# Bias gathers on GpSimd, row statistics on VectorE, and shared buffers in a three-branch layer on one Trainium2 core

## The chip, the core and the metric

The kernel runs on one core of one Trainium2 chip. The core has TensorE (PE), VectorE (DVE), ScalarE (ACT), GpSimd (POOL) and SyncE (SP), which here only issues DMAs. Each engine works through its own instructions in order and meets the others at semaphores. The metric is the time of one execution on the device in microseconds (us); lower is better.

## The reference

The input is x, 8 sequences of 1024 tokens with 256 channels, so 8192 tokens. Every branch works on the normalised rows xn.

```python
xn = (x - mean) / sqrt(var + 1e-5)
# branch 1: RMS norm, 256 -> 512, causal convolution (4 taps), state recurrence
#           with 16 states per channel, 512 -> 256
h  = xn * rsqrt(mean(xn*xn) + 1e-6) * norm_w
u  = conv(h @ Win + b_in) + conv_b
hc = hc @ A[d] + u_t * B[d];  y = hc . C[d]        # per channel d, over 1024 steps
a  = y @ Wout + b_out + xn
# branch 2: 16 experts (256 x 256), the best 2 per token, and 2 shared experts
s  = softmax(xn @ centroids.T + expert_biases)
f  = xn + sum_top2 s_e * (xn @ Wr[e].T + br[e]) + (xn @ (Ws[0]+Ws[1]).T + bs[0]+bs[1]) / 2
out = x + a + f
```

## The kernel before

The program is a row of four blocks; each engine leaves a block only when all have reached its end.

**First stage, `phase1` (0 to about 259 us).** 64 tiles of 128 tokens in 16 groups of R = 4. Per tile, ACT normalises the rows into `XN` (L315, ring of 4 groups), PE transposes them (L374) and forms the shared-expert and score product `psS` (L382) and the 512-wide projection `psU` (L389). ACT copies `psU` to `U` (L330). DVE adds the residual and picks the two best experts. POOL has two tasks. `stats(g)` (L263 to L284) makes the row scale, the offset and the RMS scale of a group from the variances, with eight small operations, two of them powers. `scatter(g)` (L286 to L292) sends the rows of a group to the regions of their experts in DRAM with 8 indirect DMAs. POOL's order is `stats(g + 2)`, `scatter(g - 1)`. The four tiles of a group can only be normalised into `XN` when the scatters of the group four before have landed. At the end SP and ACT store 16 zero tiles behind the last rows of the experts, DVE makes the table `TAB` (where each of the 144 expert tiles begins and which expert it has), and POOL finishes its scatters.

**Second stage, `powers_and_experts` (263 to 848 us).** Two tasks are woven together. The experts' task has NX = 144 tiles of 128 gathered rows: SP loads the tile into `XE` (L799, ring RX = 6), PE transposes it (`turn`, L1031), ACT copies it to `XTE`, PE multiplies it with the expert's weights `W` (`product`, L1043), DVE adds the bias to it in `YE` (L1016, ring RY = 3), SP stores `YE` (L812). The bias row of the tile's expert is loaded by SP into the same `YE` slot beforehand, spread over 128 partitions (`bias`, L807); the slot's last store must have landed. The powers' task computes powers of the state matrices: a "level" is 32 matmuls (L1064, L1068), after which ACT and DVE copy results, DVE spreads one operand (`Dm`) and POOL the other (`DT`, L875). There are two streams z = 0, 1 and NH = 8 bodies h of 22 pieces; the function `slots` sets the order for every engine: a piece of the powers, then a tile of the experts, 18 tiles in a body. Bodies 1 to 6 are a loop, bodies 0 and 7 are written out. SP's order for tile u is: load `XE` of tile u + RX - 1, store `YE` of tile u, load the bias of tile u + RY - 1, then the stores of the powers that became due:

```python
def tile(u):
    load(h, u + RX - 1)
    store(h, u)
    bias(h, u + RY - 1)
```

PE's order for tile u is the transposes of tile u + 1 and then the product of tile u. `load` and `bias` first read their tile's entry of `TAB` into a register (L796, L804).

**Third stage, `recurrence` (851 to about 1105 us)**, applies the recurrence. **Fourth stage, `phase3` (1105 to 1277 us)**: POOL gathers two expert results for each token (L1581), PE projects with Wout, DVE adds everything, SP stores.

Of the kernel before, what the change touches and what calls it, by code (L numbers as in the profile page):

```python
# [15 lines left out]
F32 = mybir.dt.float32  # L16
BF16 = mybir.dt.bfloat16
U32 = mybir.dt.uint32
# [41 lines left out]
def phase1(nc, t, s_passed, U, route, BZ, partial, rows, table, offsets):  # L60
# [3 lines left out]
    with ctx:  # L64
# [15 lines left out]
        WSraw = sb("WSraw", [P, KD, NSH, D])  # L80
        WIN = sb("WIN", [P, KD, DIN])
        normw = sb("normw", [P, KD])
        ebias = sb("ebias", [P, NE])
        shift_c = sb("shift_c", [P, NSH + 1, D])
        const = sb("const", [P, D])
        ident = sb("ident", [P, P])
# [3 lines left out]
        iota = sb("iota", [P, NE])  # L90
        down = sb("down", [P, 1])
        tileno = sb("tileno", [NE, NX])
        mhalf = sb("mhalf", [P, R])
        epsln = sb("epsln", [P, R])
        epsrms = sb("epsrms", [P, R])
        zero = sb("zero1", [P, D])
        X = sb("X", [P, RX, R, D])
        bn = sb("bn", [P, R, 6])
        mv = sb("mv", [P, 2, R, 2])
        veps = sb("veps", [P, R])  # L100
        msq = sb("msq", [P, R])
        msqe = sb("msqe", [P, R])
        vrms = sb("vrms", [P, R])
        rstd = sb("rstd", [P, 2, R])
        neg = sb("neg", [P, R])
        nmean = sb("nmean", [P, 2, R])
        rrms = sb("rrms", [P, 3, R])
        XN = sb("XN", [P, RN, R, D])
        XT = sb("XT", [P, 2, KD, P])
        acc = sb("acc", [P, RA, R, D])  # L110
# [21 lines left out]
        ended = sb("ended", [NE, 2, NX], BF16)  # L132
        own_ = sb("own_", [1, 4, NX])
        ATc = sb("ATc", [P, PG4, NST, NST])
        step_c = sb("step_c", [P, PG4, NST, NST])
# [16 lines left out]
        psB = pb("psBZ", [P, P])  # L152
# [9 lines left out]
        s_rstd = sem("p1_scale_and_offset")  # L162
# [33 lines left out]
        NCONST = 11  # L196
# [17 lines left out]
        def _(sp):  # L214
# [8 lines left out]
            for dst, src in ((normw[:], t["normw"]), (WS[:, :, D:D + NE], t["cT"]), (ident[:], t["ident"]),  # L223
                             (shift_c[:, 0:NSH, :], t["bs"]), (shift_c[:, NSH, :], t["b_out"]), (ebias[:], t["ebias"]),
                             (iota[:], t["iota"]), (before[:], t["before"]), (down[:], t["down"]), (nxt[:, 0, :], t["region"]),
                             (tileno[:], t["tileno"])):
# [30 lines left out]
        def _(pool):  # L257
            nc.gpsimd.memset(zero[:], 0.0).then_inc(s_z, 1)
            nc.gpsimd.memset(epsln[:], 1e-5)
            nc.gpsimd.memset(epsrms[:], 1e-6)  # L260
# [3 lines left out]
            def stats(g):  # L264
                b = 1 + 6 * g
                tt = nc.gpsimd.tensor_tensor
                pool.wait_ge(s_mv, R * (g + 1))
                if g >= 2:
                    pool.wait_ge(s_xn, R * (g - 1))
                tt(veps[:], mv[:, g % 2, :, 1], epsln[:], ALU.add).then_inc(s_pool, 1)  # L270
                tt(neg[:], zero[:, 0:R], mv[:, g % 2, :, 0], ALU.subtract).then_inc(s_pool, 1)
                pool.wait_ge(s_pool, b + 1)
                tt(rstd[:, g % 2, :], veps[:], mhalf[:], ALU.pow).then_inc(s_pool, 1)
                pool.wait_ge(s_pool, b + 3)
                tt(nmean[:, g % 2, :], neg[:], rstd[:, g % 2, :], ALU.mult).then_inc(s_rstd, 1)
                tt(msq[:], rstd[:, g % 2, :], rstd[:, g % 2, :], ALU.mult).then_inc(s_pool, 1)
                pool.wait_ge(s_pool, b + 4)
                tt(msqe[:], msq[:], mv[:, g % 2, :, 1], ALU.mult).then_inc(s_pool, 1)
                pool.wait_ge(s_pool, b + 5)
                tt(vrms[:], msqe[:], epsrms[:], ALU.add).then_inc(s_pool, 1)  # L280
                pool.wait_ge(s_pool, b + 6)
                if g >= 3:
                    pool.wait_ge(s_U, R * (g - 2))
                tt(rrms[:, g % 3, :], vrms[:], mhalf[:], ALU.pow).then_inc(s_rrms, 1)  # L284
# [8 lines left out]

            stats(0)
            stats(1)
            for g in range(NGR):
                if g + 2 < NGR:
                    stats(g + 2)
                if g >= 1:
                    scatter(g - 1)  # L300
# [5 lines left out]
        def _(act):  # L306
            for dst, src in ((WIN[:], t["win"]), (WSraw[:], t["ws"])):
                act.dma_start(dst, src).then_inc(s_w, 16)
# [1473 lines left out]
```

## Time and profile before

| | |
|---|---|
| Time, median of 3 runs | 1273.7 us (1272.98 to 1274.77) |
| Profiled execution | 1279.39 us, its span 1277.5 us |
| Busy PE, DVE, POOL, ACT over the span | 1005.1, 607.2, 545.7, 469.2 us |
| PE busy, 14 to 238 us | 197.0 of 224 us, granted clock 0.97 |
| PE busy, 283 to 848 us | 435.1 of 565 us, granted clock 0.85 |
| POOL busy, 14 to 238 us, 1105 to 1277 us | 168.0 of 224 us, 126.8 of 172 us |

The span is the time from the first to the last instruction of the profiled execution. Busy times hold no waits. The granted clock is the mean share of TensorE's full speed that was granted: 1.00 is 2.4 GHz, 0.50 is 1.2 GHz, and means between are mixtures of the two. "Idle before" in a row is the time for which the engine stood still just ahead of these instructions, and the name behind the arrow is what ended it. A row that ends in SPq is the issue of a DMA by SyncE; its duration is that of the issue, not of the transfer.

### The profile page before, as it was taken

How to read it: one execution, taken by the hardware profiler on the slowest of the kernel's cores; microseconds unless marked ns; L12 is line 12 of the kernel's file. 1: busy time of each engine (PE TensorE's matmuls, PEld its weight loads, DVE VectorE, ACT ScalarE, POOL GpSimd, SP SyncE). 2: the span in 40 equal slices, each digit the busy share in tenths (PEclk: the TensorE clock that was granted, in tenths of full speed). 3: DMA queues.
4: the chain of work that ended last, by engine and by line, in shares of the span. 5: the costliest groups of instructions: out<-in, count | busy, mean ns of one | idle time of the engine just before them, and what ended most of it. 6: DMA issues, size and time to landing. Idle time of an engine off the chain costs nothing. (4 is left out here: it accounts for less than half of the span.)

```text
span 1277.5 us, 28583 instructions
## 1 busy us (share of the span) xinstructions
PE 1005.1 (79%) x7692; PEld 733.6 (57%) x7693; DVE 607.2 (48%) x1801; ACT 469.2 (37%) x1407; POOL 545.7 (43%) x577
## 2 busy tenths in 40 slices
PE   5888889428787787767778786845899999798887
PEld 3445445216665565545556565634577777587776
DVE  4776565525534344443434435430445454455554
ACT  5778788302221121211112121211233333276664
POOL 3688878713120202112020211214365665477776
PEclk9999999759797897979779687975799999799999
DMA  6344543554545444544445445465456563277776
GB/s 222 108 141 156 157 137 128 200 196 120 184 120 146 120 140 133 126 149 118 144 120 138 133 126 157 137 165 133 123 128 167 121 168 95 71 214 200 202 205 178
DMA packets 195917, 189.36 MB, mean 148 GB/s; under 512 B 70437, under 2 KB 170293, under 8 KB 195509
## 3 DMA queue, kind: packets, MB, share of 16 engines
q1 hardware_dynamic: 181812, 148.56, 41.6%
q0 software_dynamic: 12288, 33.57, 8.9%
q10 hardware_dynamic: 1728, 6.29, 1.3%
q8 instruction: 27, 0.44, 0.2%
q14 instruction: 62, 0.50, 0.1%
HBM read 109.70 MB, written 78.65 MB: 147 GB/s over the span
## 5 line engine op out<-in xcount | busy, mean ns | idle before, releaser
L1043 PE MATMUL psYE<-W,XTE 128*128 x576 | 191.8, 463 | 94.9 <-DVE YE L1016 81.2
L1016 DVE TENSOR_TENSOR YE<-psYE,YE 128x256 f32<-128x256 f32 x144 | 61.0, 424 | 318.0 <-DMA YE<-in_br 310.7
L1043 PEld LDWEIGHTS psYE<-W,XTE 128*128 128x128 f32 x576 | 115.3, 222 | 137.6 <-issue 124.8
L875 POOL TENSOR_TENSOR DT<-XR,own 128x512 f32<-128x512 f32 x80 | 84.9, 1061 | 191.4 <-ACT XR L911 191.4
L290 POOL DMA_INDIRECT rows<-XN,posu x128 | 127.9, 999 | 37.5 <-issue 36.6
L1581 POOL DMA_INDIRECT G<-results,pos x128 | 126.6, 989 | 39.6 <-issue 38.7
L1612 PE MATMUL psO<-WO,YT 128*128 128x256 f32 x512 | 124.5, 387 | 17.0 <-DVE O L1675 14.1
L909 ACT ACTIVATE XR<-psA 128x64 f32<-128x64 f32 x96 | 21.4, 223 | 306.1 <-PE psB L1068 306.1
L875 POOL TENSOR_TENSOR DT<-A1T,own 128x512 f32<-128x512 f32 x16 | 17.0, 1063 | 267.7 <-DVE Dsq L1007 222.4
L389 PE MATMUL psU<-WIN,XT 128*128 128x512 f32 x256 | 124.3, 609 | 0.0
L330 ACT ACTIVATE U<-psU,rrms 64x256 f32<-64x256 f32 x256 | 119.3, 466 | 10.5 <-PE psU L389 7.9
L1612 PEld LDWEIGHTS psO<-WO,YT 128*128 128x128 f32 x512 | 93.1, 192 | 32.8 <-issue 15.1
L931 ACT ACTIVATE XTE<-psXE 128x256 f32<-128x256 f32 x144 | 55.4, 384 | 148.5 <-PE psXE L1031 147.7
L1064 PEld LDWEIGHTS psA<-XR,Dm 128*64 128x64 f32 x1536 | 62.4, 157 | 66.3 <-issue 44.4
L1423 PE MATMUL psM<-TM,US 64*128 64x80 f32 x1024 | 78.0, 298 | 25.6 <-DMA TM<-responses 15.8
L1064 PE MATMUL psA<-XR,Dm 128*64 128x64 f32 (+1 forms) x1536 | 77.1, 252 | 25.9 <-DVE Dm L875 25.9
L1031 PE MATMUL psXE<-identE,XE 128*128 128x128 f32 x288 | 68.6, 325 | 35.9 <-DMA XE<-rows 35.9
L382 PE MATMUL psS<-WS,XT 128*128 128x272 f32 x256 | 75.7, 420 | 25.7 <-ACT XT L322 23.3
L1675 DVE SCALAR_TENSOR_TENSOR O<-G,PG,O 128x256 f32<-128x256 f32 x128 | 62.2, 486 | 61.7 <-DMA G<-results,pos 50.2
L1637 ACT ACTIVATE YT<-psY,BT 128x128 f32<-128x128 f32 x248 | 70.7, 368 | 55.5 <-PE psY L1601 53.4
L1368 DVE TENSOR_TENSOR HX<-psSc,HX 128x480 f32<-128x480 f32 (+1 forms) x64 | 36.0, 562 | 109.3 <-PE psSc L1443 109.3
L1423 PEld LDWEIGHTS psM<-TM,US 64*128 64x128 f32 x1024 | 68.4, 205 | 31.8 <-issue 16.1
(183 smaller groups left out, 1764.3 us busy)
## 6 DMA issues: line engine op xcount, KB each, us to landing
XE<-rows SPq DMA_DIRECT2D x144, 128.0 KB, 2.4
YE<-in_br SPq DMA_DIRECT2D x144, 128.0 KB, 3.3
results<-YE SPq DMA_DIRECT2D x144, 128.0 KB, 2.2
DL<-stash_d SPq DMA_DIRECT2D x16, 1024.0 KB, 5.6
stash_d<-Dsq SPq DMA_DIRECT2D x48, 256.0 KB, 3.3
X<-in_x SPq DMA_DIRECT2D x16, 512.0 KB, 5.2
partial<-acc SPq DMA_DIRECT2D x16, 512.0 KB, 3.3
TM<-responses SPq DMA_DIRECT2D x32, 256.0 KB, 6.3
```

Source lines behind the costliest of these rows:

```text
L290: nc.gpsimd.indirect_dma_start(out=rows[:, :], out_offset=bass.IndirectOffsetOnAxis(ap=posu[:, g % RN, r, k:k + 1], axis=0), in_=XN[:, g % ...
L330: last = nc.scalar.activation(U[e * T:(e + 1) * T, 2 * i + h, :], psU[q][h * T:(h + 1) * T, e * D:(e + 1) * D], ACT.Copy, scale=rrms[h * T ...
L382: last = nc.tensor.matmul(psS[i % 2][:, 0:D + NE], XT[:, i % 2, k, :], WS[:, k, :], start=(k == 0), stop=(k == KD - 1))
L389: last = nc.tensor.matmul(psU[i % 2][:], XT[:, i % 2, k, :], WIN[:, k, :], start=(k == 0), stop=(k == KD - 1))
L875: return eng.tensor_tensor(out.rearrange("p j (c s) -> p j c s", c=CG), compact.unsqueeze(2).to_broadcast([P, GB, CG, NST]), own[:].unsque ...
L1031: last = nc.tensor.transpose(psX[q][:, k, :], XE[:, r, k * P:(k + 1) * P], ident[:])
L1043: last = nc.tensor.matmul(psY[q][:], XTE[:, q, k, :], W[:, k, bass.ds(col, D)], start=(k == 0), stop=(k == KD - 1))
L1064: nc.tensor.matmul(psA[z][c, j, 0:2 * (lo + m) + NST], Dm[z][:, j, c], XR[z][:, j, T - m - lo:T + NST + m + lo], start=True, stop=True)
L1423: last = nc.tensor.matmul(psM[j % 2][:, e, i * MW:(i + 1) * MW], US[half, j, i, :], TM[half, q, j, i, :], start=True, stop=True, skip_grou ...
L1581: nc.gpsimd.indirect_dma_start(out=G[:, r, k, :], out_offset=None, in_=results[:, :], in_offset=bass.IndirectOffsetOnAxis(ap=pos[:, k, i:i ...
L1612: last = nc.tensor.matmul(psO[q][:, 0:D], YT[:, q, j, :], WO[:, j, :], start=(j == 0), stop=(j == KI - 1))
L1637: last = nc.scalar.activation(YT[:, q, j, :], psY[q][:, j, :], ACT.Identity, bias=BT[:, 1, j, at(T + 1 - i)])
```

## The change

Five things are changed.

1. In the second stage the bias rows are no longer loaded by SP. POOL gathers each with an indirect DMA (`br`, one index per partition from the new table `EB`), four tiles ahead (`LEAD`), between its spreads. POOL's bodies are all written out. The rings change from 6 `XE` and 3 `YE` buffers to 3 `XE` and 6 `YE`.
2. In the first stage, POOL's `stats` shrinks to `scales`: one power over both scales and one product. The additions, a reciprocal and the products that led to them are now made on DVE (`variances`, `mean_squares`), using mean(xn*xn) = var / (var + 1e-5). DVE does them in the first step of the group before, and the moments of group g + 2 start one step later than they did.
3. The first stage's `X`, `WIN`, `acc`, `WSraw` and a scratch tile now lie in the expert weights' buffer `W`. ACT loads `W` at the end of the first stage (each half once its old contents are no longer needed, ahead of the zero tiles) instead of at the start of the second.
4. `ident`, `own` and `iota` are loaded once and shared by the blocks.
5. ACT normalises tile i + 4 after `projected(i)` instead of before it.

```diff
-    RX, RY = 6, 3
-    W = sb("W", [P, KD, NE * D])
+    RX, RY = 3, 6
...
-            for u in range(RY - 1):
-                bias(0, u)
...
                     store(h, u)
-                    if not isinstance(h, int) or TPB * h + u + RY - 1 < NX:
-                        bias(h, u + RY - 1)
...
         @block.gpsimd
         def _(pool):
-            pool.wait_ge(s_c, 16 * NCONST)
+            def bias(i):
+
+                if i >= RY:
+                    pool.wait_ge(s_st[i % RY], 16 * (i // RY))
+                nc.gpsimd.indirect_dma_start(
+                    out=YE[:, i % RY, :], out_offset=None, in_=t["br"],
+                    in_offset=bass.IndirectOffsetOnAxis(ap=EB[:, i:i + 1], axis=0)).then_inc(s_b[i % RY], 16)
+
+            for i in range(LEAD):
+                bias(i)
...
-                slots(power, lambda u: None)
-
-            bodies(pool, body)
+                def tile(u):
+                    if TPB * h + u + LEAD < NX:
+                        bias(TPB * h + u + LEAD)
+                slots(power, tile)
...
+            def scales(g):
+
+                pool.wait_ge(s_var, 4 * (g + 1))
+                if g >= 3:
+                    pool.wait_ge(s_U, R * (g - 2))
+                nc.gpsimd.tensor_tensor(scale[:, g % 3, :, :], both[:, g % 2, :, :], mhalf[:], ALU.pow).then_inc(s_rrms, 1)
+                pool.wait_ge(s_rrms, g + 1)
                 if g >= 2:
                     pool.wait_ge(s_xn, R * (g - 1))
...
+                nc.gpsimd.tensor_tensor(nmean[:, g % 2, :], neg[:, g % 2, :], scale[:, g % 3, 0, :], ALU.mult).then_inc(s_rstd, 1)
...
             exponents(NGR - 1)
+            act.wait_ge(s_acc, NT)
+            act.dma_start(W[:, 0, :], t["wr"][:, 0, :]).then_inc(s_wr, 16)
+            for b in range(RA):
+                act.wait_ge(s_st[b], 16 * (NGR // RA))
+            act.dma_start(W[:, 1, :], t["wr"][:, 1, :]).then_inc(s_wr, 16)
...
+            def variances(g):
+
+                dve.wait_ge(s_mv, R * (g + 1))
+                if g >= 2:
+                    dve.wait_ge(s_rrms, g - 1)
+                var = mv[:, g % 2, :, 1]
+                nc.vector.tensor_scalar(both[:, g % 2, 0, :], var, 1e-5, None, ALU.add).then_inc(s_var, 1)
+                nc.vector.tensor_scalar(neg[:, g % 2, :], mv[:, g % 2, :, 0], -1.0, None, ALU.mult)
+                dve.wait_ge(s_var, 4 * g + 1)
+                nc.vector.reciprocal(inverse[:], both[:, g % 2, 0, :]).then_inc(s_var, 1)
+
+            def mean_squares(g):
+
+                dve.wait_ge(s_var, 4 * g + 2)
+                tt(scaled[:], mv[:, g % 2, :, 1], inverse[:], ALU.mult).then_inc(s_var, 1)
+                dve.wait_ge(s_var, 4 * g + 3)
+                nc.vector.tensor_scalar(both[:, g % 2, 1, :], scaled[:], 1e-6, None, ALU.add).then_inc(s_var, 1)
```

SyncE's queue in the second stage, one tile of a written-out body: before, the bias load and its read of the table, the load of `XE` and its read, the store.

```order
L804 TENSOR_LOAD TAB
L804 ISA x2
L807 REGISTER_ALU
L807 DMA YE<-in_br 128x256
L796 TENSOR_LOAD TAB
L796 ISA x2
L799 ISA
L799 DMA XE<-rows 128x256
L812 DMA results<-YE 128x256
```

The same tile on the same engine in the changed kernel:

```order
L817 TENSOR_LOAD TAB
L817 ISA x2
L820 ISA
L820 DMA XE<-rows 128x256
L825 DMA results<-YE 128x256
```

One of three transfers per tile, and one of two reads of the table, has left SyncE.

GpSimd from the start of the second stage, before: two spreads of `A1T`, ten of `XR`, then the loop, which begins alike.

```order
L879 UNCONDITIONAL_BRANCH
L875 TENSOR_TENSOR DT<-A1T,own 128x512 x2
L875 TENSOR_TENSOR DT<-XR,own 128x512 x10
L744 UNCONDITIONAL_BRANCH
L744 ISA
```

The same place in the changed kernel:

```order
L888 UNCONDITIONAL_BRANCH
L894 DMA YE<-in_br,EB 128x256 x4
L884 TENSOR_TENSOR DT<-A1T,own 128x512 x2
L894 DMA YE<-in_br,EB 128x256
L884 TENSOR_TENSOR DT<-XR,own 128x512
L894 DMA YE<-in_br,EB 128x256
L884 TENSOR_TENSOR DT<-XR,own 128x512
```

Four gathers now stand ahead of the first spread, and one between any two spreads of the levels.

VectorE in the first stage, the first step of a group, before:

```order
L436 TENSOR_TENSOR X<-X,const 128x1024
L444 TENSOR_TENSOR acc<-psS,X 128x256
L445 TENSOR_TENSOR sc<-psS,ebias 128x16
L426 BN_STATS bn<-X 128x6
L449 MAX sc<-sc 128x8
L432 BN_AGGR mv<-bn 128x2
L453 MAX_INDEX idx<-sc 128x8
```

The same step in the changed kernel, where `X` and `acc` are parts of `W` and print under that name:

```order
L444 TENSOR_TENSOR W<-W,const 128x1024
L452 TENSOR_TENSOR W<-psS,W 128x256
L453 TENSOR_TENSOR sc<-psS,ebias 128x16
L457 MAX sc<-sc 128x8
L422 BN_AGGR mv<-bn 128x2
L461 MAX_INDEX idx<-sc 128x8
L430 TENSOR_SCALAR both<-mv 128x4
L431 TENSOR_SCALAR neg<-mv 128x4
L433 RECIPROCAL inverse<-both 128x4
L438 TENSOR_TENSOR scaled<-mv,inverse 128x4
L440 TENSOR_SCALAR both<-scaled 128x4
```

The moments (`BN_STATS`) of two groups ahead have left this step for the next one, and five small operations stand at its end.

## Rows read from the trace of the kernel before

**Rows 1.** Stretches view, second stage: engines busy, granted clock, DMA share, GB/s.

```profile
283.00:848.00 565.00, 435.05 (x4505) 325.77 (x4504) 250.85 (x678) 109.34 (x478) 99.47 (x94) 0.85 0.48 137
```

**Rows 2.** Page's groups of instructions, engines of the tile pipeline.

```profile
L1043 PE MATMUL psYE<-W,XTE 128*128 x576 | 191.8, 463 | 94.9 <-DVE YE L1016 81.2
...
L1016 DVE TENSOR_TENSOR YE<-psYE,YE 128x256 f32<-128x256 f32 x144 | 61.0, 424 | 318.0 <-DMA YE<-in_br 310.7
...
L1031 PE MATMUL psXE<-identE,XE 128*128 128x128 f32 x288 | 68.6, 325 | 35.9 <-DMA XE<-rows 35.9
```

**Rows 3.** Timeline of SyncE's queue in a looped body.

```profile
437.47 0.36 SPq L812 DMA_DIRECT2D results<-YE  x1
438.74 0.34 SPq L807 DMA_DIRECT2D YE<-in_br  x1
439.98 0.33 SPq L799 DMA_DIRECT2D XE<-rows  x1
440.58 0.36 SPq L812 DMA_DIRECT2D results<-YE  x1
```

**Rows 4.** Timeline of GpSimd: starts of two consecutive looped bodies.

```profile
485.10 1.07 POOL L875 TENSOR_TENSOR DT<-A1T,own 128x512 f32<-128x512 f32 x1 [32.10 <-DVE Dsq L1007]
...
559.96 1.07 POOL L875 TENSOR_TENSOR DT<-A1T,own 128x512 f32<-128x512 f32 x1 [32.55 <-DVE Dsq L1007]
```

**Rows 5.** Timeline of SyncE's queue where the loop turns back.

```profile
493.79 0.92 SPq L836 DMA_DIRECT2D stash_d<-Dsq  x2
498.76 0.36 SPq L799 DMA_DIRECT2D XE<-rows  x1
```

**Rows 6.** Timeline of TensorE: one piece at full clock, second stage.

```profile
354.69 0.68 PE L1064 MATMUL psA<-XR,Dm 128*64 128x64 f32 x16
...
355.77 0.44 PE L1031 MATMUL psXE<-identE,XE 128*128 128x128 f32 x2
356.27 1.13 PE L1043 MATMUL psYE<-W,XTE 128*128 x4
357.33 0.69 PE L1064 MATMUL psA<-XR,Dm 128*64 128x64 f32 x16
```

**Rows 7.** Page's DMA issues of the second stage: KB, median us to landing.

```profile
XE<-rows SPq DMA_DIRECT2D x144, 128.0 KB, 2.4
YE<-in_br SPq DMA_DIRECT2D x144, 128.0 KB, 3.3
```

**Rows 8.** Timeline of GpSimd, first stage: scatters and one group's statistics.

```profile
43.79 1.19 POOL L290 DMA_INDIRECT rows<-XN,posu  x1 [0.20 <-issue]
...
53.94 0.97 POOL L290 DMA_INDIRECT rows<-XN,posu  x1 [0.30 <-issue]
...
56.09 1.03 POOL L273 TENSOR_TENSOR rstd<-veps,mhalf 128x4 f32<-128x4 f32 x1
...
59.55 1.04 POOL L290 DMA_INDIRECT rows<-XN,posu  x1 [0.19 <-issue]
...
257.63 0.96 POOL L290 DMA_INDIRECT rows<-XN,posu  x1 [0.30 <-issue]
```

**Rows 9.** Groups by line in the first stage: ScalarE's row normalisation.

```profile
L315 ACT ACTIVATE XN<-X,nmean,rstd 128x256 f32<-128x256 f32 x60 | 36.0, 600 | 30.1 <-DMA rows<-XN,posu 26.3 <-POOL nmean L275 2.5
```

**Rows 10.** Timeline of TensorE in the first stage: two consecutive token tiles.

```profile
21.18 1.08 PE L382 MATMUL psS<-WS,XT 128*128 128x272 f32 x4
...
24.04 1.08 PE L382 MATMUL psS<-WS,XT 128*128 128x272 f32 x4
```

**Rows 11.** Timeline at the hand-over: second stage's first issue, first level product.

```profile
263.24 0.35 SPq L780 DMA_DIRECT2D Cv<-in_C  x1
...
283.12 1.12 PE L1064 MATMUL psA<-XR,Dm 128*64 128x64 f32 x16
```

**Rows 12.** Page's groups of instructions: GpSimd's spreads and final gathers.

```profile
L875 POOL TENSOR_TENSOR DT<-XR,own 128x512 f32<-128x512 f32 x80 | 84.9, 1061 | 191.4 <-ACT XR L911 191.4
...
L1581 POOL DMA_INDIRECT G<-results,pos x128 | 126.6, 989 | 39.6 <-issue 38.7
```

More of the change, by code:

```diff
@@ L57, in wait_apart, with phase1 @@
     eng.sem_inc(passed, 1)
-def phase1(nc, t, s_passed, U, route, BZ, partial, rows, table, offsets):
+def phase1(nc, t, s_passed, s_wr, U, W, EB, ident, own, iota, route, BZ, partial, rows, table, offsets):
     ctx = ExitStack()
@@ L306, in _ @@
         def _(act):
[L307 removed]
+            for dst, src in ((WIN, t["win"]), (WSraw, t["ws"])):
                 act.dma_start(dst, src).then_inc(s_w, 16)
@@ L561, in _ @@
                 mean_var(0, r)
+            variances(0)
+            mean_squares(0)
             nc.vector.memset(mask[:, 0:2, :], 0.0)
@@ L585, in _ @@
             dve.wait_ge(s_prep, 1)
+            variances(1)
+            mean_squares(1)
             def step(g, r):
@@ L590, in step @@
                 summed(g, r)
-                if g + 2 < NGR:
+                ahead = g + 2 < NGR
+                if ahead and r == 1:
+                    moments(g + 2, 0)
+                    moments(g + 2, 1)
+                if ahead and r >= 2:
                     moments(g + 2, r)
                 top(g, r)
-                if g + 2 < NGR:
-                    mean_var(g + 2, r)
+                if ahead and r == 2:
+                    mean_var(g + 2, 0)
+                    mean_var(g + 2, 1)
+                if ahead and r == 3:
+                    mean_var(g + 2, 2)
+                if 1 <= g < NGR - 1 and r == 0:
+                    mean_var(g + 1, 3)
                 experts(g, r)
+                if 1 <= g < NGR - 1 and r == 0:
+                    variances(g + 1)
+                    mean_squares(g + 1)
                 if g >= 1:
@@ L662, in _, with powers_and_experts @@
             stepped(nc.vector.tensor_tensor(shift[:], shift2[:, 0, :], shift2[:, 1, :], ALU.subtract))
-def powers_and_experts(nc, t, s_passed, route, BZ, QC, rows, results, table, offsets, stash_d, stash_y, stash_q):
+def powers_and_experts(nc, t, s_passed, s_wr, W, EB, ident, own, iota, route, BZ, QC, rows, results, table, offsets, stash_d, stash_y, stash_q):
     ctx = ExitStack()
@@ L777, in _ @@
         def _(sp):
-            for dst, src in ((Cv[:], t["C"]), (own[:], t["own"]), (ident[:], t["ident"]),
-                             (iota[:], t["iota"])):
-                sp.dma_start(dst, src).then_inc(s_c, 16)
+            sp.dma_start(Cv[:], t["C"]).then_inc(s_c, 16)
             def matrices(h, z):
@@ L892, in power @@
                         spread(nc.gpsimd, DT[z][:], XR[z][:, :, T:T + NST]).then_inc(s_dt[z], 1)
-                slots(power, lambda u: None)
-            bodies(pool, body)
+                def tile(u):
+                    if TPB * h + u + LEAD < NX:
+                        bias(TPB * h + u + LEAD)
+                slots(power, tile)
+            for h in range(NH):
+                body(h)
         @block.scalar
         def _(act):
-            act.wait_ge(s_c, 16 * NCONST)
-            for k in range(KD):
-                act.dma_start(W[:, k, :], t["wr"][:, k, :]).then_inc(s_w, 16)
             act.wait_ge(s_clear, 4)
@@ L1101, in _, with recurrence @@
             bodies(pe, body)
-def recurrence(nc, t, s_passed, U, POSF, TOPV, QC, PG, FX, BT, table, offsets, heads, stash_d, stash_y, stash_q, posd):
+def recurrence(nc, t, s_passed, ident, own, U, POSF, TOPV, QC, PG, FX, BT, table, offsets, heads, stash_d, stash_y, stash_q, posd):
     ctx = ExitStack()
@@ L1131, in recurrence @@
         Yc = sb("Yc", [P, 2, GB, T])
-        own = sb("ownR", [P, CG])
         KC = sb("KC", [P, KI, 2])
@@ L1488, in _, with phase3 @@
             bodies(pe, body)
-def phase3(nc, t, s_passed, U, PG, FX, BT, partial, results, out):
+def phase3(nc, t, s_passed, ident, U, PG, FX, BT, partial, results, out):
     ctx = ExitStack()
```

136 lines of the change are left out of this document (50 added, 86 removed).

## The prediction

> **What bounds the kernel now.** I read the stretches first, to see where the time lies; then the groups, for waits; then, for each long stretch, the timeline of the queue that nobody waits for by name.
>
> The second stage is 565 us long and TensorE is busy for 435 of them, at a mean clock of 0.85 [rows 1]. VectorE's bias addition waited 310.7 us for the bias transfer, and TensorE's expert product 81.2 us for that addition. The transposes waited for `XE` only at the start (35.9 us in all), since six buffers keep the rows ahead [rows 2]. It looks like slow bias transfers in a ring of three. The queue shows something else: SyncE issues store, bias and row load every 440.58 - 437.47 = 3.11 us without a gap that a wait would leave [rows 3]. 18 tiles make 56.0 us. Consecutive looped bodies are 559.96 - 485.10 = 74.9 us apart [rows 4]. When the loop turns back, SyncE's next load comes 4.05 us after the end of its last issue, where 0.9 us are usual behind an issue: 3.15 us [rows 3, 5]. This leaves 15.7 us for the 20 other transfers of a body, 0.8 us each. So SyncE's issuing is the bound of a looped body, and the bias wait is its symptom.
>
> In the first stage GpSimd is the bound. Its first scatter starts at 43.79, its last at 257.63. One group's statistics put 59.55 - 53.94 = 5.61 us between two scatters; 127 intervals and 12 statistics (groups 4 to 15) fill the time exactly if a scatter takes 1.27 us and the statistics 4.33 us [rows 8]. ScalarE waited 26.3 us for scattered `XN` buffers [rows 9], while TensorE can do a tile in 24.04 - 21.18 = 2.86 us [rows 10], 11.4 us for a group against GpSimd's 8 x 1.27 + 4.33 = 14.5.
>
> **Second stage, the bias on GpSimd.** SyncE loses the bias: load to store stays 0.60 us, and store to load should cost what store to bias does, 1.27 us, as both read the table and wait [rows 3]. That is 1.87 us a tile, 18 x 1.87 + 15.7 + 3.15 = 52.5 us a body. SyncE is then no longer the bound. The bias is gathered four tiles ahead, so VectorE shouldn't wait for it. GpSimd has, in a level's piece, a spread of 1.06 us and a gather of 0.99 + 0.30 [rows 12], 2.35 us; a piece takes TensorE 357.33 - 354.69 = 2.64 us at full clock [rows 6]. It fits, narrowly.
>
> What is late next is the row load, because its ring is now three deep. SyncE loads tile i + 2 only behind the store of tile i - 1, which waits for the addition i - 1. TensorE transposes tile i + 2 ahead of product i + 1. So there is a loop of two tiles: product ends; addition with its wake-up 0.52 [rows 2]; store issued 0.10 later; load 1.27 later [rows 3]; landed 2.4 later [rows 7]; wake-up 0.05; transposes 0.50 and product 1.06 [rows 6]. Sum 5.90 us for two tiles, 2.95 a tile, above TensorE's 2.64. The 20 other transfers stand in the same queue between store and load, and each of the two interleaved chains meets about half of them, 7.8 us. A body is then 9 x 5.90 + 7.8 + 3.15 = 64.1 us. Transposes and product are longer at the low clock: the mean 0.85 means 30% of the time at 1.2 GHz [rows 1], and I take 1.3 us more for 0.3 x 9 steps, 3.5 us. **67.6 us** against 74.9, for six looped bodies -43.8 us. The two written-out bodies have 565 - 6 x 74.9 = 115.6 us together; they never pay the turn back and their register work is short, so the same sum without 3.15, and with a little less per issue, gives 61 each against 57.8: +6.4. Second stage: **-37 us**, with bounds. If the clock stays full and the waits fall into each other, 62 us a looped body: -77. If the two written-out bodies and the turn cost more, 71: -15.
>
> **The hand-over.** The first level's product came 283.12 - 263.24 = 19.9 us after the stage's first issue [rows 11], because row loads queued behind `W`. With `W` loaded before, SyncE needs five small issues of 0.4 to 0.5, then two row loads of at most 1.27 us each [rows 3]: 4.7, landed 2.4 us later [rows 7]. GpSimd's four gathers take 4 x 1.29 = 5.2 us ahead of its first spread and are hidden by that. A first product at the low clock, 2 x 1.06 [rows 6], puts the first level at about 9.3: **-10.6 us**. `W` now competes with the zero tiles and the last 16 scatters of the first stage, and ScalarE's zero tiles queue behind it. GpSimd's own last scatters cover nearly all; I take +1, between 0 and the whole 10.6.
>
> **First stage.** GpSimd keeps a power over 8 instead of 4 columns and one product. The power of 4 columns took 1.03 us [rows 8], and no row shows one of 8: it costs between 1.03 and 2.06. With product, gaps and some blocking the statistics take 1.6 to 3.5 us; I take 2.5, nearer the double power, as the power is far dearer than other small operations and so seems to pay by column. Scatter 0 starts about 2.3 us later, since the scales of group 3 stand ahead of it and their variances now come in the next group's first step. 43.8 + 2.3 + 127 x 1.27 + 12 x 2.5 = 237.4 against 257.6: **-20 us**, bounds -31 and -8. VectorE's five additional small operations, about 1 us a group, lie in the shadow of a group of at least 12.6 us. TensorE's side would end at about 203 and leave 16 scatters, 20 us: 223 is the floor. So -31 is possible and no more.
>
> **The rest.** The third stage's SyncE queue is two issues shorter, about 0.4 us each: -0.5. The fourth is bound by 128 gathers of 0.99 + 0.30 us, which wait for nothing [rows 12]: 0. The reordering on ScalarE is counted as 0; where normalisation must wait for scatters, it no longer holds up the projection's copies.
>
> **Sum** on the profiled execution's time: 1279.4 - 37 - 10.6 + 1 - 20 - 0.5 = 1212.3. The median of the runs is 0.45% below that execution, so 1212.3 x 1273.7 / 1279.4 = **1207 us**.
>
> **A rule against this change.** GpSimd's indirect DMAs issued here took 0.99 us in the mean, in the fourth stage beside a VectorE of additions [rows 12], and 1.19 at the first scatter beside other work [rows 8]. The Trainium skill (SBUF — State Buffer, "Who interferes with whom") says that VectorE's two-port copies lock GpSimd out of the port it needs to write descriptors, so that such a DMA waits for the end of the copy. VectorE's copies in a level read PSUM, so by that rule few would lock. The row would leave the sum as it is; the rule carried through every gather would lead to the second rival.
>
> **The rivals.**
> 1. The rows come in time. If load and landing take 0.6 us less than I count, TensorE's own work of 435 / 8 = 54 us bounds a body [rows 1]: second stage about 440 us, total 1279.4 - 125 - 30 = 1124, or 1120 in the median. Speaks for it: SyncE would have time (52.5). Against: the load is behind the addition in one queue, and half of the other transfers too. With the clock alone at full, 1185. Both together 20%, nearer 1185.
> 2. GpSimd becomes late. If a gather beside VectorE takes twice its 0.99 us, a level's piece takes 1.06 + 1.98 + 0.30 = 3.34 us on GpSimd, 0.39 more than 2.95, in ten pieces of eight bodies: +32, 1239 us. Speaks for it the narrow 2.35 against 2.64; against it, that a spread is needed only two pieces later. 13%.
> 3. It becomes slower: the ring of three meets slow landings. 72 times 0.1 us more landing is 7.2 us; at 0.92 us more than 2.4, 3.3 us, all of the gain is gone. The bias rows landed in 3.3 us in the same queue [rows 7], all 128 partitions from one DRAM row, which the row loads don't do. At 3.7 us the kernel takes 1300. Now transfers are fewer on this queue, so 8%.
> 4. The new sharing helps only outside of the second stage (a third limit there): 1244. 4%.
>
> **How the numbers follow.** My own case, 1185 to 1230, has 55%. The range for 8 in 10 goes from 1150 (into rival 1) to 1245 (into rival 2 and 4). Faster by over 0.2% (about what a measurement of this kernel can tell from no change) 0.90, within 0.02, slower 0.08.
>
> **What would show it.** Right: VectorE's wait for the bias transfer nearly gone; TensorE's transposes waiting for `XE`, some 0.3 us a tile and 3 to 5 us at each turn back; SyncE with gaps before its stores; looped bodies of 66 to 69 us; the last scatter near 237; first level about 9 us after the stage's first issue. Wrong: bodies near 55 us, or GpSimd named by the waits of the levels' products; a `scales` power of 1 us (then the first stage gains 30), or ScalarE and VectorE named by GpSimd's waits (then it gains less).

## The result: slower by 4%, where 5% faster was forecast

The changed kernel takes 1326.3 us (median of 4 runs, 1322.57 to 1328.94) against 1274.2 of the kernel before beside it: ratio 1.041, 95% interval [1.038, 1.043]. The forecast was 1207, range 1150 to 1245. It is missed by 119 us, on the wrong side of no change.

Where the 47.1 us between the two profiled spans (1277.5 and 1324.6) lie, by the same events in both traces:

| stretch | before | after | difference | forecast |
|---|---|---|---|---|
| start to the second stage's first issue | 263.24 | 294.38 | **+31.1** | -20, +1 |
| from there to the first level's product | 19.88 | 9.90 | **-10.0** | -10.6 |
| from there to the third stage's first issue | 568.4 | 598.2 | **+29.8** | -37 |
| from there to the end | 426.0 | 422.2 | **-3.8** | -0.5 |

Only the hand-over came as forecast. Here it is in the timeline of the changed kernel: the last scatter, the stage's first issue, GpSimd's first gather, the row loads, GpSimd's first spread and the first level's product (columns: start, duration, engine, line; it answers to [rows 11]).

```profile
288.19 0.96 POOL L274 DMA_INDIRECT rows<-XN,posu  x1 [0.30 <-issue]
...
294.38 0.35 SPq L801 DMA_DIRECT2D Cv<-in_C  x1
...
295.12 0.99 POOL L894 DMA_INDIRECT YE<-in_br,EB  x1 [5.96 <-POOLq L64]
...
297.39 2.56 SPq L820 DMA_DIRECT2D XE<-rows  x3
...
301.27 2.07 POOL L884 TENSOR_TENSOR DT<-A1T,own 128x512 f32<-128x512 f32 x2
...
304.28 1.12 PE L1083 MATMUL psA<-XR,Dm 128*64 128x64 f32 x16
```

**Second stage after.** The page's groups that answer to [rows 2], with the gather that replaces SyncE's bias load, and the landing of the row loads that answers to [rows 7]:

```profile
L1062 PE MATMUL psYE<-W,XTE 128*128 x576 | 198.0, 475 | 61.8 <-ACT XTE L951 46.9
L894 POOL DMA_INDIRECT YE<-in_br,EB x144 | 144.9, 1006 | 167.9 <-DMA results<-YE 144.8
...
L1036 DVE TENSOR_TENSOR YE<-psYE,YE 128x256 f32<-128x256 f32 x144 | 60.9, 423 | 214.8 <-PE psYE L1062 214.6
L1050 PE MATMUL psXE<-ident,XE 128*128 128x128 f32 x288 | 71.2, 336 | 108.1 <-DMA XE<-rows 107.4
...
XE<-rows SPq DMA_DIRECT2D x144, 128.0 KB, 2.6
```

VectorE's wait for the bias is gone from its row, as forecast. In its place TensorE's transposes wait 107.4 us for `XE`: 26.7 of them at the hand-over and 80.7 between the levels, where they had no such wait before (the 35.9 of [rows 2] lie all at the start). The product waits 46.9 us for what the page calls ScalarE's `XTE`. TensorE is busy for 451 us of the stage's 598 at a mean clock of 0.84; columns as in [rows 1]:

```profile
304.28:902.44 598.16, 451.05 (x4505) 341.75 (x4504) 261.83 (x679) 110.83 (x478) 238.16 (x234) 0.84 0.48 131
```

The six looped bodies, by GpSimd's first spread in body 1 and in body 7 as in [rows 4]; first before:

```profile
340.40 1.06 POOL L875 TENSOR_TENSOR DT<-A1T,own 128x512 f32<-128x512 f32 x1 [28.83 <-DVE Dsq L1007]
...
783.38 1.07 POOL L875 TENSOR_TENSOR DT<-A1T,own 128x512 f32<-128x512 f32 x1 [31.99 <-DVE Dsq L1007]
```

then after:

```profile
372.95 1.06 POOL L884 TENSOR_TENSOR DT<-A1T,own 128x512 f32<-128x512 f32 x1 [3.10 <-issue]
...
828.18 1.07 POOL L884 TENSOR_TENSOR DT<-A1T,own 128x512 f32<-128x512 f32 x1 [4.31 <-issue]
```

A looped body takes 75.9 us in the mean after and 73.8 before (the 74.9 of [rows 4] is one pair), where 67.6 was forecast. Six of them make 12 us of the 29.8. The written-out bodies 0 and 7 make the other 18: together 125.4 us before and 143.0 after, from the first level's product to body 1 and from body 7 to the third stage's first issue. One turn of the loop of two tiles, from product to product, in the timeline of the changed kernel:

```profile
480.66 1.13 PE L1062 MATMUL psYE<-W,XTE 128*128 x4 [0.62 <-ACT XTE L951]
...
481.92 0.43 DVE L1036 TENSOR_TENSOR YE<-psYE,YE 128x256 f32<-128x256 f32 x1 [1.57 <-PE psYE L1062]
...
482.58 0.36 SPq L825 DMA_DIRECT2D results<-YE  x1
...
483.84 0.33 SPq L820 DMA_DIRECT2D XE<-rows  x1
...
486.08 0.44 PE L1050 MATMUL psXE<-ident,XE 128*128 128x128 f32 x2
...
487.09 0.48 PE L1062 MATMUL psYE<-W,XTE 128*128 x1 [0.58 <-ACT XTE L951]
```

Product to the addition's end 1.69 us, store issued 0.23 later, load 1.26 after the store, transposes 2.24 after the load, product 1.01 after the transposes: 6.43 us, where the forecast had 5.90. Only the last step is far off. [rows 6] had 0.50 us from transposes to product (start to start), in a piece that waited for nothing. In the whole stage the transposes waited for rows 62 times, and the product then started 1.15 us behind them in the mean.

**First stage after.** One turn around the engines, in the timeline of the changed kernel: VectorE's last variance, GpSimd's power and offset, ScalarE's first normalisation and its copy `XT`, TensorE's product; and behind that the constant's addition and the last variance of the next group, on VectorE, with GpSimd's next power:

```profile
226.56 0.17 DVE L440 TENSOR_SCALAR both<-scaled 128x4 f32<-128x4 f32 x1
...
226.81 1.67 POOL L264 TENSOR_TENSOR scale<-both,mhalf 128x8 f32<-128x8 f32 x1 [4.59 <-DVE both L440]
...
228.56 0.20 POOL L268 TENSOR_TENSOR nmean<-neg,scale 128x4 f32<-128x4 f32 x1
...
228.79 0.60 ACT L299 ACTIVATE XN<-W,nmean,scale 128x256 f32<-128x256 f32 x1 [3.06 <-POOL nmean L268]
...
229.42 0.38 ACT L306 ACTIVATE XT<-psX 128x256 f32<-128x256 f32 x1
...
229.85 1.23 PE L371 MATMUL psS<-WS,XT 128*128 128x272 f32 x4 [3.07 <-ACT XT L306]
...
240.27 1.23 DVE L444 TENSOR_TENSOR W<-W,const 128x1024 f32<-128x1024 f32 x1 [2.22 <-ACT XN L299]
...
243.25 0.17 DVE L440 TENSOR_SCALAR both<-scaled 128x4 f32<-128x4 f32 x1
...
243.51 1.67 POOL L264 TENSOR_TENSOR scale<-both,mhalf 128x8 f32<-128x8 f32 x1 [4.25 <-DVE both L440]
```

The turn takes 243.51 - 226.81 = 16.7 us, for a group that GpSimd served in 14.5 before. Every engine in it waits for the next. Four of the twelve turns from 49.28 to 243.51 are shorter (15.0 to 15.3 us), and the mean is 16.2; ahead of each power GpSimd waits 2.5 to 4.6 us for the variances, 44.5 us in the twelve.

### The profile page after: what moved, and what is told of

It reads as the page before. It is cut to its first block and busy times, and to the rows that moved or that the text cites. A ratio compares the mean times of both kernels' runs of the same rounds, so it can differ in the third digit from the quotient of the medians.

```text
span 1324.6 us, 27480 instructions
## 1 busy us (share of the span) xinstructions
PE 1037.8 (78%) x7693; PEld 750.7 (57%) x7694; DVE 624.1 (47%) x1883; ACT 473.8 (36%) x1407; POOL 657.3 (50%) x623
## 3 DMA queue, kind: packets, MB, share of 16 engines
q0 software_dynamic: 19200, 52.45, 16.2%
## 5 line engine op out<-in xcount | busy, mean ns | idle before, releaser
L1062 PE MATMUL psYE<-W,XTE 128*128 x576 | 198.0, 475 | 61.8 <-ACT XTE L951 46.9
L894 POOL DMA_INDIRECT YE<-in_br,EB x144 | 144.9, 1006 | 167.9 <-DMA results<-YE 144.8
L1062 PEld LDWEIGHTS psYE<-W,XTE 128*128 128x128 f32 x576 | 119.5, 230 | 105.7 <-issue 92.4
L1050 PE MATMUL psXE<-ident,XE 128*128 128x128 f32 x288 | 71.2, 336 | 108.1 <-DMA XE<-rows 107.4
L1591 POOL DMA_INDIRECT G<-results,pos x128 | 123.6, 966 | 39.5 <-issue 38.7
L378 PE MATMUL psU<-W,XT 128*128 128x512 f32 x256 | 134.3, 651 | 0.0
L314 ACT ACTIVATE U<-psU,scale 64x256 f32<-64x256 f32 x256 | 119.8, 468 | 29.6 <-PE psU L378 26.4
L1622 PEld LDWEIGHTS psO<-WO,YT 128*128 128x128 f32 x512 | 93.1, 192 | 29.3 <-issue 16.2
L371 PE MATMUL psS<-WS,XT 128*128 128x272 f32 x256 | 77.9, 428 | 40.5 <-ACT XT L306 40.1
L1050 PEld LDWEIGHTS psXE<-ident,XE 128*128 128x128 f32 x288 | 35.0, 167 | 122.2 <-DMA XE<-rows 112.4
L371 PEld LDWEIGHTS psS<-WS,XT 128*128 128x128 f32 x256 | 45.0, 195 | 83.4 <-ACT XT L306 75.4
L1296 POOL TENSOR_TENSOR YB<-Yc,own 128x2048 f32<-128x2048 f32 x16 | 57.9, 3621 | 63.8 <-PE psC L1468 63.7
L1685 DVE SCALAR_TENSOR_TENSOR O<-G,PG,O 128x256 f32<-128x256 f32 x128 | 62.4, 487 | 56.2 <-DMA G<-results,pos 44.5
```

What stands on the lines that cost most here:

```text
L314: last = nc.scalar.activation(U[e * T:(e + 1) * T, 2 * i + h, :], psU[q][h * T:(h + 1) * T, e * D:(e + 1) * D], ACT.Copy, scale=scale[h * ...
L371: last = nc.tensor.matmul(psS[i % 2][:, 0:D + NE], XT[:, i % 2, k, :], WS[:, k, :], start=(k == 0), stop=(k == KD - 1))
L378: last = nc.tensor.matmul(psU[i % 2][:], XT[:, i % 2, k, :], WIN[:, k, :], start=(k == 0), stop=(k == KD - 1))
L894: nc.gpsimd.indirect_dma_start(out=YE[:, i % RY, :], out_offset=None, in_=t["br"], in_offset=bass.IndirectOffsetOnAxis(ap=EB[:, i:i + 1], ...
L1050: last = nc.tensor.transpose(psX[q][:, k, :], XE[:, r, k * P:(k + 1) * P], ident[:])
L1062: last = nc.tensor.matmul(psY[q][:], XTE[:, q, k, :], W[:, k, bass.ds(col, D)], start=(k == 0), stop=(k == KD - 1))
```

## The theories

**Second stage: the loop of the rows.** Three row buffers, with the load of tile u+2 queued behind the store of tile u-1, make a loop through product, addition, SyncE and landing, and TensorE's load of the product's column from the table `TAB` is exposed in it. Rival: GpSimd's gathers, which waited 144.8 us for stores, hold everything.

**First stage: a loop of latency.** The variances of group g+1 come in step (g,0), which needs all normalisations of group g; ScalarE wants the result for the first normalisation of group g+1, one tile later. Rivals: the power over 8 columns on GpSimd, ScalarE's new order, or something else that came into the stage.

## The experiments

### Six row buffers

```
-        RX, RY = 3, 6
+        RX, RY = 6, 6
-        moved = sb("moved", [P, NT, TOPK])
+        moved = Dsq[1][:, 1, 0, :].rearrange("p (a k) -> p a k", k=TOPK)
```

> The changed kernel with six row buffers instead of three (the positions' helper tile laid into a buffer that is idle then, to make room). Theory A, the loop of three row buffers (landing, transposes, address load, product, addition, store and load in one queue) sets the second stage at 75 us a body: with six buffers SyncE's issues (52.5) and GpSimd's 18 x 2.35 come next, bodies of 60 to 64 us, second stage about 100 us shorter, total near 1225. Theory B, GpSimd's gathers and their waits for the stores set it: bodies stay at 74 to 76 us, total within 10 us of 1326. First stage the same in both, last scatter at 288.

Measured: 1153.3 us (1151.67 to 1155.48), ratio to the kernel before 0.903 [0.901, 0.906]. Two one-time waits at the start of the first stage now share the semaphores of their neighbours, since the three new buffers need one each. First its second stage as a stretch, then the page's group of the product:

```profile
307.18:732.48 425.30, 377.56 (x4505) 294.94 (x4504) 247.80 (x679) 109.32 (x478) 239.48 (x234) 0.95 0.67 184
```

```profile
L1060 PE MATMUL psYE<-W,XTE 128*128 x576 | 165.0, 410 | 9.5 <-issue 2.5
...
XE<-rows SPq DMA_DIRECT2D x144, 128.0 KB, 3.0
```

425 us instead of 598, 53.2 a body (an eighth of the stage, here and in the runs below), which is below the range that the theory gave. TensorE is busy for 377.6 of the 425 us, and most of what it still waits for are GpSimd's spreads (29.4 us ahead of the level products). The landing became longer (3.0 against 2.6 us) and cost nothing visible. TensorE's same instructions were busy for 377.6 us instead of 451, with fewer waits between them and a mean granted clock of 0.95 instead of 0.84. The row loop is shown, and rival 3 of the prediction, slow landings, is not what made it slow. Nor do GpSimd's gathers hold everything: they still waited 115.2 us for stores.

### The row load one store earlier in SyncE's queue

```
-for u in range(RX - 1):
+for u in range(RX):
     load(0, u)
...
 def tile(u):
-    if not isinstance(h, int) or TPB * h + u + RX - 1 < NX:
-        load(h, u + RX - 1)
+    if not isinstance(h, int) or TPB * h + u + RX < NX:
+        load(h, u + RX)
     store(h, u)
```

> The changed kernel with its three row buffers, and SyncE's row load moved one store earlier in its queue: the load of row tile u+3 stands ahead of the store of tile u, where that of u+2 stood (it waits for the transposes of tile u alone). Theory A, the loop is made by the queue's order (the load stands behind the store, and so behind the product and addition of the tile before): bodies fall from 75.9 to 54 to 62 us, total 1150 to 1215. Theory B, three buffers are too few for a landing of 2.6 us whatever the order: bodies stay above 70, total above 1280.

Measured: 1188.2 us (1181.34 to 1189.83), ratio 0.929 [0.925, 0.934]. The three buffers stayed. The page's group of the transposes:

```profile
L1050 PE MATMUL psXE<-ident,XE 128*128 128x128 f32 x288 | 65.4, 311 | 53.9 <-DMA XE<-rows 53.9
```

The second stage takes 460.6 us (57.6 a body), 137.6 less than with the old place of the same load. So most of it was not the three buffers as such but the place of the load behind a store that waits for the tile before; three more buffers, with the old place, give 425.3, another 35 us less.

### The product's column loaded ahead of the wait for rows

```
-def product(h, u):
+def product(h, u, col):
...
-    col = pe.value_load(TAB[0:1, 1, at(i)], min_val=0, max_val=(NE - 1) * D)
...
 def tile(u):
+    col = pe.value_load(TAB[0:1, 1, at(TPB * h + u)], min_val=0, max_val=(NE - 1) * D)
     turn(h, u + 1)
-    product(h, u)
+    product(h, u, col)
```

> The changed kernel with TensorE's load of the product's column moved ahead of the transposes of the next tile, and so of their wait for rows. Theory A, the 0.6 us between transposes and product is this address load, exposed since TensorE waits for rows ahead of it, and it lies in the two-tile loop: that gap falls to 0.1, and 72 x 0.5 to 0.57 us come off, 35 to 40 us, total about 1288. Theory B, the gap is ScalarE's copy of the turned rows, as the profile names it: gap and total stay, within 5 us of 1326.

Measured: 1276.5 us (1269.77 to 1280.68), ratio 1.000 [0.997, 1.002]: this one line takes back the loss of the change within the interval of the measurement, and it is worth more than the 35 to 40 us that were expected. TensorE's timeline:

```profile
482.59 0.44 PE L1050 MATMUL psXE<-ident,XE 128*128 128x128 f32 x2 [0.47 <-DMA XE<-rows]
482.89 1.12 PE L1061 MATMUL psYE<-W,XTE 128*128 x4
```

Product 0.30 us behind the transposes, where it was 1.01 in the turn above, and without a wait for `XTE`. Over all transposes that waited for rows the mean is 0.32 instead of 1.15. The name in the profile was wrong: the product needs the `XTE` of the tile before, long done. The second stage is 52.1 us shorter. TensorE stands idle in it for 145 us, where it was 147: the gap ahead of the product is gone, and the transposes wait longer for rows in its place (138.5 us between the levels instead of 80.7). What fell is its busy time, from 451.1 to 400.8 us, with the mean granted clock up from 0.84 to 0.91. The 0.58 and 0.62 us for which the product was said to wait for `XTE` in the turn above fit the `tensor_load` floor of about 600 ns that the Trainium skill states (DMA: Bandwidth & Descriptors, "Latency and other measured facts").

### The buffers of before, gather two tiles ahead

```
-        RX, RY = 3, 6
+        RX, RY = 6, 3
...
-        LEAD = 4
+        LEAD = 2
```

> The changed kernel with the buffers of before (six for rows, three for bias and result) and GpSimd's gather two tiles ahead instead of four. Theory A, only the rows' ring was the loop: bodies of 54 to 60 us, total 1155 to 1210. Theory B, with three result buffers the gather of tile u+2 waits for the store of tile u-1 to land, VectorE's addition waits for the bias again and GpSimd's spreads stand behind the waiting gather: bodies of 65 to 75 us, total 1240 to 1320.

Measured: 1174.4 us (1171.63 to 1179.38), ratio 0.919 [0.915, 0.923], 56.1 us a body: the first theory's time. The waits of the second are there all the same, in the page's groups:

```profile
L894 POOL DMA_INDIRECT YE<-in_br,EB x144 | 142.4, 989 | 200.5 <-DMA results<-YE 187.0
...
L1036 DVE TENSOR_TENSOR YE<-psYE,YE 128x256 f32<-128x256 f32 x144 | 60.9, 423 | 140.2 <-DMA YE<-in_br,EB 113.1
```

They mostly run beside TensorE's work: 448.4 us for the stage against 425.3 with six and six. The change with its gathers on GpSimd, but with the buffers of before and a lead of two, makes the second stage 120 us shorter than before.

### Variances a group sooner

```
-                if 1 <= g < NGR - 1 and r == 0:
-                    mean_var(g + 1, 3)
+                    mean_var(g + 2, 3)
                 experts(g, r)
-                if 1 <= g < NGR - 1 and r == 0:
-                    variances(g + 1)
-                    mean_squares(g + 1)
+                if ahead and r == 3:
+                    variances(g + 2)
+                    mean_squares(g + 2)
```

> The changed kernel with VectorE's variances of group g+2 at the end of step (g,3) instead of in step (g+1,0). Theory A, a latency loop through the late variances (variances, power, offset, normalisation, 3 tiles, next variances) sets 16.7 us a group: the loop opens, GpSimd's own work of 8 scatters and 2.5 to 3 us of powers sets it, 13 us a group, last scatter at 235 to 245, total about 1280. Theory B, GpSimd's 8-column power and scatters or ScalarE's order are the bound: last scatter stays at 280 or more, total within 8 us of 1326.

Measured: 1284.1 us (1279.78 to 1290.66), ratio 1.007 [1.005, 1.009]; 42 us less than with the change as it was. The last scatter starts at 246.52. Groups of the first stage (0 to 260 us of it), ScalarE's normalisation and GpSimd's power, in this kernel:

```profile
L299 ACT ACTIVATE XN<-W,nmean,scale 128x256 f32<-128x256 f32 x60 | 36.0, 600 | 10.9 <-POOL nmean L268 4.9 <-DMA rows<-XN,posu 4.7
L264 POOL TENSOR_TENSOR scale<-both,mhalf 128x8 f32<-128x8 f32 x15 | 30.6, 2038 | 28.9 <-DVE both L440 28.6
```

and in the changed kernel:

```profile
L299 ACT ACTIVATE XN<-W,nmean,scale 128x256 f32<-128x256 f32 x60 | 36.0, 600 | 39.2 <-POOL nmean L268 35.0 <-DMA rows<-XN,posu 3.0
L264 POOL TENSOR_TENSOR scale<-both,mhalf 128x8 f32<-128x8 f32 x15 | 25.8, 1722 | 77.9 <-DVE both L440 77.9
```

GpSimd's wait for the variances falls from 77.9 to 28.6 us and ScalarE's for the offset from 35.0 to 4.9. Of the 28.6, 26.4 lie ahead of the first scatter; in the twelve groups behind it GpSimd waits only 2.2 us for variances, where it was 44.5. The loop is shown. GpSimd bounds the stage again.

The power takes 1.67 us in some groups of this run and 2.04 to 2.50 in others. The timeline shows what decides: whether VectorE's addition of the constant, 1.23 us with both operands in SBUF, is already running when the power starts.

```profile
147.75 1.23 DVE L444 TENSOR_TENSOR W<-W,const 128x1024 f32<-128x1024 f32 x1 [1.46 <-ACT XN L299]
148.02 2.48 POOL L264 TENSOR_TENSOR scale<-both,mhalf 128x8 f32<-128x8 f32 x1
...
161.32 1.67 POOL L264 TENSOR_TENSOR scale<-both,mhalf 128x8 f32<-128x8 f32 x1
161.73 1.23 DVE L444 TENSOR_TENSOR W<-W,const 128x1024 f32<-128x1024 f32 x1 [1.42 <-ACT XN L299]
```

In the eight powers from 56.07 to 148.02 that start beside a running addition, the excess over 1.67 is what is left of the addition, less 0.13 to 0.15 us. Both kinds stand right behind a scatter.

### The first stage's statistics as before

```
-                pool.wait_ge(s_var, 4 * (g + 1))
...
+                tt(rstd[:, g % 2, :], veps[:], mhalf[:], ALU.pow).then_inc(s_pool, 1)
...
+                tt(rrms[:, g % 3, :], vrms[:], mhalf[:], ALU.pow).then_inc(s_rrms, 1)
...
+                if i + R < NT:
+                    normal(i + R)
                 if i % R == 1 and i > R:
                     exponents(i // R - 1)
                 projected(i)
-                if i + R < NT:
-                    normal(i + R)
...
-                if 1 <= g < NGR - 1 and r == 0:
-                    variances(g + 1)
-                    mean_squares(g + 1)
```

> The changed kernel with the first stage's row statistics, VectorE's step order and ScalarE's order as in the kernel before (seven operations on GpSimd). Theory A, the late variances lengthen the first stage: last scatter back from 288 to 255 to 260, total 31 us less, about 1295. Theory B, something else that the change brought into the first stage (buffers inside the weights' tile, 12 instead of 11 constants) does it: last scatter stays above 280, total within 8 us of 1326.

Measured: 1299.1 us (1295.53 to 1308.37), ratio 1.020 [1.015, 1.026], 27 us less than the change. The last scatter is at 261.45, 3.8 us later than in the kernel before and a little outside of what was expected. Where these 3.8 us come from stays open; five kernels here whose first stage is that of the changed kernel have their last scatter between 287.90 and 291.14, so most of it may be the difference between one execution and another. (The edit brings all eight operations of before back to GpSimd, not seven.) What is left of the loss lies in the second stage: 590.9 us against 568.4.

### ScalarE's order as before, with the variances early

```
+                if i + R < NT:
+                    normal(i + R)
                 if i % R == 1 and i > R:
                     exponents(i // R - 1)
                 projected(i)
-                if i + R < NT:
-                    normal(i + R)
```

> The changed kernel with the variances a group sooner (1284 us) and ScalarE's normalisation back ahead of the projection's copies. Theory A, with the variances early GpSimd's scatters and powers bound the first stage and ScalarE's order is worth nothing: last scatter at 246 +- 3, total 1284 +- 5. Theory B, the new order of ScalarE is what keeps the waits for scattered buffers off the copies: with the old one the last scatter is 5 to 15 us later.

Measured: 1291.8 us (1287.13 to 1299.97), ratio 1.012 [1.007, 1.016]; last scatter at 253.89, 7.4 us later than with the new order. The group of the normalisation in the first stage:

```profile
L299 ACT ACTIVATE XN<-W,nmean,scale 128x256 f32<-128x256 f32 x60 | 36.0, 600 | 22.5 <-DMA rows<-XN,posu 18.9 <-POOL nmean L268 2.2
```

Theory A missed. ScalarE's wait for scattered buffers, 4.7 us with the new order, is 18.9 with the old one, and it then stands ahead of the projection's copies. The new order is worth about 7 us, more than the 1.9 us by which the last scatters differ among the four runs that have it and the early variances.

### The three edits together, and a shorter lead of the gathers

Six row buffers, early variances and the early column:

> The changed kernel with six row buffers, the variances a group sooner and the product's column loaded ahead of the transposes: the three edits of the runs before, together. Theory A, the stages are independent and TensorE alone bounds the second stage once six buffers are there: 1153 less 42 for the first stage, and nothing for the column, since TensorE no longer waits for rows and its sequencer runs ahead: 1108 to 1114. Theory B, the column's load is exposed in every tile: another 0.3 x 144 = 43 us less, about 1070.

Measured: 1107.7 us (1106.0 to 1110.27), ratio 0.868 [0.865, 0.872]. If the gains of buffers and variances add up, they alone would give 1153.3 - 42.2 = 1111; the column is then worth about 3 us here, hardly more than the noise, and 50 in the changed kernel. Where TensorE doesn't wait for rows, the place of its address load hardly matters.

Here GpSimd's spreads had become what TensorE waits for, since they stand behind gathers that wait for stores. With `LEAD` 3 instead of 4 and nothing else:

> The three edits together (1108 us), and GpSimd's gather three tiles ahead instead of four, so that it waits for the store of tile u-3 instead of u-2. Theory A, the gather's wait for the store (121 us in all) holds GpSimd's spreads behind it and TensorE waits for those (29.6 us between 310 and 680): the waits shrink and the second stage gets 15 to 35 us shorter, total 1075 to 1095. Theory B, GpSimd's spread and gather are late by their own durations (2.35 us against TensorE's 2.67): within 5 us of 1108.

Measured: **1090.8 us** (1089.04 to 1092.46), ratio 0.856 [0.852, 0.859], the best of all. The page's group of the gathers, first with four tiles ahead, then with three:

```profile
L891 POOL DMA_INDIRECT YE<-in_br,EB x144 | 145.5, 1010 | 143.7 <-DMA results<-YE 121.0
```

```profile
L891 POOL DMA_INDIRECT YE<-in_br,EB x144 | 145.1, 1008 | 116.2 <-DMA results<-YE 87.0
```

The second stage is 405.0 us instead of 421.8. In the same stretch (310 to 660 us) the wait of TensorE's level products for GpSimd's spreads fell from 29.6 to 2.8 us, and all their waits from 33.3 to 17.6, as VectorE's spread `Dm` now comes last for 13.8. With `LEAD` 2:

> As the run with three tiles, with the gather two tiles ahead. Theory A: six result buffers leave the store 4 tiles to land, so GpSimd doesn't wait, but a gather that is issued two tiles ahead (5.3 us) with a landing near 3 us may be late at the low clock never; same time as with three tiles within 5 us. Theory B: VectorE's addition waits for the bias again (as with three result buffers, 92 us between 310 and 680) and the total is 10 to 60 us above the run with three tiles.

Measured: 1096.2 us (1094.23 to 1096.69), ratio 0.859 [0.856, 0.863], 5.3 us above three tiles, at the edge between the two expectations: VectorE does wait for the bias again, but only 11.1 us between 310 and 660. Of two, three and four tiles, three is best here; by how much is less certain.

## Why the prediction was wrong

- **What bounded the second stage before: right.** With the bias off SyncE's queue and the row and bias buffers as before a body takes 56.1 us, so the queue was the bound. That it was the issuing, and not the landing of 3.3 us of these transfers, rests on the gapless queue of [rows 3]; no run separates the two. The 52.5 us a body that were summed for SyncE without the bias are too high: with three tiles of lead a body takes 50.6 (405.0 / 8), SyncE's other transfers included.
- **"What is late next is the row load": right in kind, too small in size.** The loop is there and takes 6.43 us in the turn shown where 5.90 was summed. The step that was mis-sized is "transposes 0.50 and product 1.06": 0.50 came from a piece in which TensorE waited for nothing, and after a wait for rows it is 1.15 in the mean, since the load of the column then lies open. 9 x 0.53 makes 4.8 us a body. The rest of the 8.3 us between 67.6 and 75.9 lies in the 14.45 us summed for other transfers, the turn back and the clock (75.9 - 9 x 6.43 = 18.0 measured), which I can't split further. With the early column the stage is 52 us shorter, at a granted clock of 0.91 instead of 0.84; how much of the 52 is the clock is open.
- **Written-out bodies "61 each": wrong.** They take 68.7 and 74.3 us, 21 more than forecast together. The same sum without the turn back is 67.6 - 3.15 = 64.5; the "little less per issue" that led from there to 61 had no number. The 57.8 each of before had 3.4 us of the stage's start left out and too long a looped body taken off (they took 57.3 and 68.2). No run took these bodies apart.
- **First stage -20: wrong in sign.** With -19 forecast for this stretch and +31.1 measured it is 50 us of the miss; the second stage, of several terms, is 67. The prediction saw that the variances "now come in the next group's first step" and charged that to scatter 0 alone. It kept GpSimd as the bound and never followed ScalarE, TensorE and VectorE around a group. The early variances show the cost: 42 us. The sign was on record ("ScalarE and VectorE named by GpSimd's waits"), but only as a smaller gain. GpSimd's own terms were sized 2.5 us a group; with the loop open the 12 statistics take (246.52 - 44.95 - 127 x 1.27) / 12 = 3.4 us, near the upper bound of 3.5, because the power takes 2.04 us in the mean: 1.67 by itself, more where VectorE's addition was running first.
- **ScalarE's reordering "counted as 0": wrong** by 7 us, on the good side.
- **VectorE's five operations "in the shadow": wrong.** They are short (0.8 us from the first to the last), but they stood in the loop.
- **Hand-over -10.6: right**, 19.9 to 9.9 us, and by the path that was forecast, the first row tiles: they were there 6.6 us after the first issue where 7.1 was summed, and the transposes and ScalarE's copy, 1.3 us, which the sum left out, came on top. **W's competition +1:** last scatter to first issue went from 5.6 to 6.2 us.
- **"The rest" -0.5:** the third and fourth stages are 3.8 us shorter. The wait for `TM` is 5 us less in the page; I didn't examine it.
- **The rule on the shared port.** The row decided rightly for the gathers: in the second stage one took 1006 ns in the mean, against 966 in the fourth stage of the same execution and 989 before [rows 12], so gathers beside this stage's VectorE were hardly held. By that, the Trainium skill's rule (SBUF — State Buffer, "Who interferes with whom") changes nothing in this stage; rival 2 didn't come. What VectorE did hold was GpSimd's power in the first stage, in the run with the early variances, by up to 0.83 us.
- **The chances.** Slower had 8%, for slow landings. The kernel became slower by two other mechanisms, a mis-sized loop and one that no rival named. The loop of the first stage could have been followed in the code's order; the open load of the column could be suspected there, but before the change no transposes between the levels waited for rows, so no row gave its price.

## What to carry to other kernels

When work is moved between engines, follow one item around all of them until it meets itself again: a value that is made one step later costs nothing on its engine and everything in such a loop. A ring of buffers is as deep as its queue's order lets it be: a load that stands behind a store which waits for the compute of the tile before has in effect lost a buffer, and moving it one place made the stage 138 us shorter here. Place an engine's address loads ahead of its waits, and set the lead of a prefetch so that its own wait for a free buffer doesn't hold what is queued behind it.

## What the runs showed of the hardware

- TensorE's address load, where it stands behind a wait for rows, puts the product 1.15 us behind the transposes in the mean, against 0.32 us with the load moved ahead (62 and 97 cases). The profile names ScalarE's copy as the releaser. Where TensorE rarely waited for rows (six row buffers) the move was worth about 3 us in all.
- GpSimd's power on 128 partitions: 1.03 us for 4 columns [rows 8] and 1.67 for 8, so it grows by less than the columns. It takes up to 2.50 where a VectorE addition of two SBUF operands (1.23 us) was already running; where the power started first, it took 1.67 and the addition its 1.23.
- TensorE's mean granted clock was 0.84 in the second stage of 598 us with 147 us idle, 0.91 in that of 546 us with 145 idle, and 0.95 in that of 425 us with 48 idle. The sum of idle time alone doesn't set it, and no run here separates what does. The same product instructions took 475 ns in the mean in the first and 410 in the last.
